# Attention of an audio tower: shorter lags between a quad's steps, the end of attention written out, the first loads reordered

### What is the reference?

```python
def reference(x, ...):                      # x: 64 clips x 375 frames x 128
    # tokens: patches of 16 frames, stride 8 -> 46 tokens a clip (the clips are padded with zeros)
    tokens = jnp.einsum('bnpd,edp->bne', patches, Wr) + b
    h = tokens
    # attention: 8 heads of 16, softmax over the clip's 46 tokens
    h = h + _L0_attn_ref(_layernorm(h, axis=-1), w_qkv, w_out, b_out)
    # 64 experts, all computed for every token; weights of the top 42, others 0
    logits = x @ router_w + router_b        # x = _layernorm(h)
    top_w, top_idx = jax.lax.top_k(jax.nn.softmax(logits, axis=-1), 42)
    top_w = jax.nn.softmax(top_w, axis=-1)
    comb = jnp.zeros((N, E)).at[..., top_idx].set(top_w)
    hid = jax.nn.gelu(jnp.einsum('td,edh->teh', xt, w1) + b1, approximate=False)   # 128 -> 256
    y = jnp.einsum('teh,ehd->ted', hid, w2) + b2
    return h + jnp.einsum('ted,te->td', y, comb)
```

### What was edited?

- In the embedding turns each step of a quad comes earlier: scores and softmax of quad t-3 in the turn of its projections, flip, weighing, output projection and residual of t-4. The second norm and routing of group g come two turns earlier (from 2g+6), and all groups' router weights are transposed in one bank (2).
- The seven turns behind the embedding are replaced by a list for each engine. In it the flips use banks 6 and 7, the second norms of groups 5 and 7 bank 5, and the last three groups' norm buffers lie in `xn`. The router weights of the last two groups are transposed behind the expert network's first and second six matmul blocks.
- Start: the clearing of the frame buffer is cut to its padding and done by VectorE, the identity is made first, half of the first frames is issued by ScalarE's queue, and the second group's frames are asked for before the expert weights. The transpose of `b1` moves to turn 1.

The diff, cut to its core (ScalarE's and GpSimd's lists, which follow the same order, are left out):

```diff
+        def norm_buffers(g):
+
+            at, of = (free_at, gflat) if g <= LAST_MIXED else (g % 2 * 3 * GN, xn)
+            return [of[:, at + k * GN:at + (k + 1) * GN] for k in range(3)]
...
-        LN_BANK, TOKEN_BANK = 4, 5
+        LN_BANK, TOKEN_BANK, COMB_BANK = 4, 5, 2
+
+        def norm_bank(g):
+
+            return 5 if g in (GROUPS - 3, GROUPS - 1) else LN_BANK
+
+        def flip_bank(i, j):
+
+            return 6 + j if i >= EMBED_TURNS - 4 else j
+
...
+        COMBINED = {(0, 1): GROUPS - 2, (1, 1): GROUPS - 1}
...
-            at, pos = {"centre": (8, 4), "square": (9, 0), "variance": (9, 0), "eps": (9, 0), "invert": (9, 0),
-                       "spread": (9, 2), "scaled": (9, 2), "x_hi": (9, 3), "x_lo": (9, 4), "logits": (9, 3),
-                       "q0": (9, 3), "exp": (9, 4), "q1": (10, 0), "q2": (10, 2), "gates": (10, 3), "q3": (11, 1), "cw": (11, 4)}[what]
-            return 2 * g + at, pos
...
+        NORM_AT = {"centre": (6, 4), "square": (7, 0), "variance": (7, 0), "eps": (7, 0), "invert": (7, 0),
+                   "spread": (7, 2), "scaled": (7, 2), "x_hi": (7, 3), "x_lo": (7, 4), "logits": (7, 3),
+                   "q0": (7, 3), "exp": (7, 4), "q1": (8, 0), "q2": (8, 1), "gates": (8, 2), "q3": (9, 0), "cw": (9, 3),
+                   "combine": (11, 3)}
...
+            for p in range(0, GP, 2):
+                frames(sp, 0, p)
...
+            for p in range(GP):
+                sp.wait_ge(s_xt, 2 * p + 2)
+                frames(sp, 1, p)
             for e in range(2):
                 weights(e, e)
-            with sp.Fori(1, GROUPS) as g:
+            with sp.Fori(2, GROUPS) as g:
...
-            pool.memset(gflat[:, 0:GP * STRIDE * D], 0.0).then_inc(s_xzero, 1)
+            pool.memset(ident[:, :], 0.0).then_inc(s_ident, 1)
+            pool.wait_ge(s_ident, 1)
+            pool.affine_select(out=ident[:, :], in_=ident[:, :], compare_op=ALU.not_equal, fill=1.0, base=0,
+                               pattern=[[-1, P]], channel_multiplier=1).then_inc(s_ident, 1)
...
+                if i:
+                    pool.wait_ge(at_s["s"], i)
...
-                if i >= 3:
-                    pe.wait_ge(at_s["res"], i - 2)
+                if i >= 2:
+                    pe.wait_ge(at_s["res"], min(i - 1, QUADS - 3))
+                if i >= 9:
+                    pe.wait_ge(r_s["ct"], min((i - 7) // 2, LAST_MIXED - 1))
...
-                if i >= 2:
-                    pe.wait_ge(at_s["pt"], i - 1)
+                if 1 <= i <= QUADS - 4:
+                    pe.wait_ge(at_s["pt"], i)
...
-                pe.wait_ge(at_s["sub"], min(i + 2, QUADS))
+                if i > QUADS - 4:
+                    pe.wait_ge(at_s["pt"], i)
                 for j in range(2):
                     for c in range(4):
                         m = 2 * (c % 2)
-                        mm = pe.transpose(PT_PS[j][:, c, :], prob[:, i % 2, c // 2, j, m:m + 2, :], ident[:, :])
+                        mm = pe.transpose(ps[:, flip_bank(i, j), c * P:(c + 1) * P], prob[:, i % 2, c // 2, j, m:m + 2, :], ident[:, :])
                 mm.then_inc(at_s["t"], 1)
...
+                    if pos == 0 and quad(t, 3) is not None:
+                        project_in(t - 3)
+                    if pos == 0 and first_norm(t) is not None:
+                        first_centre(first_norm(t))
+                    for g in due(t, pos, "variance"):
+                        second_variance(g)
+                    if pos == 1 and quad(t, 4) is not None:
+                        flip(t - 4)
                     if pos == 1 and first_norm(t) is not None:
-                        variance(first_norm(t), ln)
+                        variance(first_norm(t), ln, LN_BANK, sq)
+                    for g in due(t, pos, "spread"):
+                        second_spread(g)
+                    if pos == 2 and quad(t, 4) is not None:
+                        weigh(t - 4)
+                    if pos == 2 and quad(t, 3) is not None:
+                        scores(t - 3)
                     if pos == 3 and first_norm(t) is not None:
-                        spread(first_norm(t), ln)
-                    for g in due(t, pos, "variance"):
-                        variance(g, l2)
-                    for g in due(t, pos, "spread"):
-                        spread(g, l2)
+                        spread(first_norm(t), ln, LN_BANK, diag)
+                    if pos == 3 and quad(t, 4) is not None:
+                        project_out(t - 4)
                     for g in due(t, pos, "logits"):
                         logits(g)
+                    for g in due(t, pos, "combine"):
+                        combine(g, t - 2)
                     for g in due(t, pos, "centre"):
                         second_centre(g)
-                    if pos == 2 and quad(t, 5) is not None:
-                        flip(t - 5)
-                    if pos == 3 and quad(t, 5) is not None:
-                        weigh(t - 5)
-                    if pos == 4 and quad(t, 5) is not None:
-                        project_out(t - 5)
                     if pos < 4:
                         unit(t, pos)
-                for g in COMBINED.get(t, ()):
-                    if t == EMBED_TURNS + 1:
-                        pe.wait_ge(s_b1, 1)
-                    combine(g, COMB_BANK[g])
+
+            Z = GROUPS - 1
+            project_in(QUADS - 3)
+            first_centre(Z)
+            second_centre(Z - 2)
+            variance(Z, ln, LN_BANK, sq)
+            flip(QUADS - 4)
+            second_variance(Z - 2)
+            scores(QUADS - 3)
+            weigh(QUADS - 4)
+            spread(Z, ln, LN_BANK, diag)
+            project_out(QUADS - 4)
+            second_spread(Z - 2)
+            project_in(QUADS - 2)
+            logits(Z - 2)
+            flip(QUADS - 3)
+            project_in(QUADS - 1)
+            scores(QUADS - 2)
+            weigh(QUADS - 3)
+            project_out(QUADS - 3)
+            combine(Z - 4)
+            second_centre(Z - 1)
+            flip(QUADS - 2)
+            scores(QUADS - 1)
+            weigh(QUADS - 2)
+            second_variance(Z - 1)
+            project_out(QUADS - 2)
+            combine(Z - 3)
+            second_spread(Z - 1)
+            logits(Z - 1)
+            flip(QUADS - 1)
+            weigh(QUADS - 1)
+            project_out(QUADS - 1)
+            second_centre(Z)
+            second_variance(Z)
+            combine(Z - 2)
+            second_spread(Z)
+            logits(Z)
...
-            pe.wait_ge(r_s["ct"], GROUPS - 2)
-            combine(GROUPS - 2, COMB_BANK[GROUPS - 2])
             for j in range(2):
                 for t in range(NB):
                     up(j * NB, t, (0, j), j or t >= 2)
-                    if (j, t) == LAST_COMBINED:
-                        combine(GROUPS - 1, COMB_BANK[GROUPS - 1])
+                    if (j, t) in COMBINED:
+                        combine(COMBINED[j, t])
...
         def _(act):
+            act.wait_ge(s_xzero, 1)
+            for p in range(1, GP, 2):
+                frames(act, 0, p)
...
+            dve.memset(xin[64:96, :, (T - N * STRIDE) * D:], 0.0).then_inc(s_xzero, 1)
...
                         for g in due(t, pos, f"q{q}"):
                             route(g, q)
-                    if pos < 4 and embedded(t) is not None and embedded(t)[0] + 1 < GROUPS:
+                    for g in due(t, pos, "eps"):
+                        second_eps(g)
+                    if pos == 1 and first_norm(t) is not None:
+                        plus_eps(first_norm(t), 0, ln)
+                    for g in due(t, pos, "scaled"):
+                        second_normal(g)
+                    if pos == 2 and quad(t, 3) is not None:
+                        shift(t - 3)
+                    if pos == 3 and first_norm(t) is not None:
+                        first_normal(first_norm(t))
+                    if pos == 3 and quad(t, 4) is not None:
+                        residual(t - 4)
+                    if pos < 4 and embedded(t)[0] + 1 < GROUPS:
                         frames_lo(embedded(t)[0] + 1, embedded(t)[1] + pos)
+
+            dve.wait_ge(s_b1, 1)
+            hidden_biases(0, 0)
+            Z = GROUPS - 1
+            total(QUADS - 4)
+            route(Z - 3, 1)
+            plus_eps(Z, 0, ln)
+            route(Z - 3, 2)
+            second_eps(Z - 2)
+            first_normal(Z)
+            shift(QUADS - 3)
+            residual(QUADS - 4)
+            second_normal(Z - 2)
+            route(Z - 3, 3)
+            total(QUADS - 3)
+            route(Z - 2, 0)
+            shift(QUADS - 2)
+            route(Z - 2, 1)
+            total(QUADS - 2)
+            residual(QUADS - 3)
+            shift(QUADS - 1)
+            route(Z - 2, 2)
+            total(QUADS - 1)
+            residual(QUADS - 2)
+            second_eps(Z - 1)
+            route(Z - 2, 3)
+            second_normal(Z - 1)
+            residual(QUADS - 1)
```

(163 more changed lines are left out.)

190 lines of the change are left out of this document (80 added, 110 removed).

### What did one profiled run look like?

One profiled execution on the slowest core, in us unless ns is written; L12 is line 12 of the kernel. 1 busy time (PEld: TensorE's weight loads), 2 busy tenths in 40 slices (PEclk: granted clock), 3 DMA queues, 4 the chain that ended last, 5 costly groups with the idle time before them and its releaser, 6 DMA issues.

```text
span 1329.1 us, 21737 instructions
## 1 busy us (share of the span) xinstructions
PE 1272.7 (96%) x6828; PEld 1050.7 (79%) x6828; DVE 1108.8 (83%) x1349; ACT 949.9 (71%) x1437; POOL 331.4 (25%) x296
## 2 busy tenths in 40 slices
PE   5999998669999999999999999999999999999998
PEld 4888875447888888888888888888888888888886
DVE  3456765548999999999999999999999999999997
ACT  2455543347878888787878887878788887888786
POOL 3234433311222222222222222222222222222220
PEclk8999997659999999999999999999999999999999
DMA  5322100043333333333333333333233333333321
GB/s 171 98 71 66 29 1 1 1 122 104 111 107 107 107 107 107 107 107 111 118 116 123 116 107 107 107 107 107 107 107 107 112 121 117 122 114 107 107 99 46
DMA packets 44850, 129.69 MB, mean 98 GB/s; under 512 B 4818, under 2 KB 32786, under 8 KB 36754
## 3 DMA queue, kind: packets, MB, share of 16 engines
q1 hardware_dynamic: 44818, 129.26, 29.7%
HBM read 126.98 MB, written 2.26 MB: 97 GB/s over the span
## 4 chain that ended last, share of the span: by engine, by line
PE 92%; DVE 3%; ACT 2%; SPq 1%; issue 1%; POOL 1%; DMA 0%; DVEq 0%; ACTq 0%; POOLq 0%
PE ps L689 13%; PE ps L679 13%; PE ps L678 13%; PE ps L680 13%; PE ps L691 13%; PE ps L690 13%; PE ps L488 2%; PE ps L472 1%; PE ps L489 1%; PE ps L490 1%; PE ps L544 1%; PE ps L561 1%; PE ps L496 1%; PE ps L572 1%; PE ps L510 1%
## 5 line engine op out<-in xcount | busy, mean ns | idle before, releaser
L869 ACT ACTIVATE gbuf<-ps,b_col 128x512 f32<-128x512 f32 (+1 forms) x768 | 511.8, 666 | 200.6 <-PE ps L680 200.3
L1066 DVE TENSOR_TENSOR gbuf<-gbuf,cbuf 128x1024 f32<-128x1024 f32 (+1 forms) x384 | 511.5, 1332 | 73.2 <-ACT gbuf L869 62.6
L1073 DVE TENSOR_TENSOR parts_lo<-gbuf,parts_hi 128x1024 fp32r<-128x1024 f32 (+1 forms) x384 | 475.1, 1237 | 6.1 <-ACT parts_hi L878 6.1
L878 ACT ACTIVATE parts_hi<-gbuf 128x1024 fp32r<-128x1024 f32 (+1 forms) x384 | 390.3, 1017 | 4.0 <-DVE gbuf L1066 4.0
L689 PE MATMUL ps<-parts_lo,w_hi 128*128 128x512 f32 (+1 forms) x768 | 299.6, 390 | 0.7 <-DVE parts_lo L1073 0.7
L679 PE MATMUL ps<-x_hi,w_lo 128*128 128x512 f32 (+1 forms) x768 | 295.0, 384 | 0.0
L680 PE MATMUL ps<-x_hi,w_hi 128*128 128x512 f32 (+1 forms) x768 | 294.5, 383 | 0.0
L678 PE MATMUL ps<-x_lo,w_hi 128*128 128x512 f32 (+1 forms) x768 | 294.0, 383 | 0.1
L691 PE MATMUL ps<-parts_hi,w_hi 128*128 128x512 f32 (+1 forms) x768 | 293.5, 382 | 0.0
L690 PE MATMUL ps<-parts_hi,w_lo 128*128 128x512 f32 (+1 forms) x768 | 293.0, 382 | 0.0
L379 POOL TENSOR_TENSOR pool_tick<-eps_cols 128x1 f32<-128x1 f32 x62 | 12.0, 193 | 768.1 <-PE ps L691 768.1
(11 more groups left out here) (125 smaller groups left out, 885.6 us busy)
## 6 DMA issues: line engine op xcount, KB each, us to landing
cbuf<-comb_scratch SPq DMA_DIRECT2D x62, 1472.0 KB, 6.4
w_raw<-in_L_ffn_w SPq DMA_DIRECT2D x128, 128.0 KB, 5.9
gbuf<-in_x SPq DMA_DIRECT2D x32, 256.0 KB
gbuf<-in_x SPq DMA_DIRECT2D x32, 112.0 KB
cbuf<-comb_scratch SPq DMA_DIRECT2D x4, 512.0 KB, 4.7
out_y<-cbuf SPq DMA_DIRECT2D x5, 256.0 KB, 2.8
W_raw<-in_L_tok_W SPq DMA_DIRECT2D x1, 1024.0 KB, 4.9
cbuf<-comb_scratch SPq DMA_DIRECT2D x2, 448.0 KB, 4.5
```

What stands on the lines that cost most here:

```text
L869: act.activation(gbuf[:, gs, s:s + m], ps[:, 6 + t % 2, 0:m], ACT.Gelu, bias=b1_col[:, b, :]).then_inc(gelu_done, 1)
L878: act.activation(g_hi[:, gs, s:s + n], gbuf[:, gs, s:s + n], ACT.Copy).then_inc(hi_done, 1)
L1066: dve.tensor_tensor(gbuf[:, gs, s:s + n], gbuf[:, gs, s:s + n], cbuf[:, cs, s:s + n], ALU.mult).then_inc(mul_done, 1)
L1073: dve.tensor_tensor(g_lo[:, gs, s:s + n], gbuf[:, gs, s:s + n], g_hi[:, gs, s:s + n].bitcast(F32), ALU.subtract).then_inc(lo_done, 1)
```

### How fast was the old version?

| | us |
|---|---|
| median of 3 runs (lowest to highest) | 1331.72 (1330.38 to 1333.28) |
| profiled execution, its own time | 1330.83 |
| span of its profile | 1329.1 |
| busy PE / DVE / ACT / POOL | 1272.7 / 1108.8 / 949.9 / 331.4 |

### What did the forecast say?

TensorE was taken to bound the embedding, and latency of dependent steps, stretched by the low clock, the attention tail. Embedding +7, tail -30 and start -4 summed to -27 us, so 1304.5 us, range 1291 to 1319 us.

### What happened to the run time?

Change in run time: -1.8%.

The changed kernel takes 1308.13 us (median of 4 runs, 1307.52 to 1308.6) against 1331.36 us before (4 runs): ratio 0.9824, 95% interval 0.9806 to 0.9841, 23.2 us less.

The account below looks back on a forecast made before the run.

Parts of the forecast that it names:

- The start, forecast at -4 us: Before the first embedding matmuls: the 3.51 us clearing goes and the second group's frames are asked for earlier, minus 4 us.
- The embedding stretch, forecast at +7 us: In the full embedding stretch: moved work costs about 5 us at full clock, new stalls 2 us, plus 7.
- The tail, forecast at -30 us: Attention's end up to the expert network: less TensorE work and idle, from 91 to about 61 us, minus 30.
- Written-out lists: In the tail: written-out order with own banks overlaps quads, norms and routing; idle about 8 us instead of 29.6.
- Own banks and buffers: In the tail: own banks, with the written-out order, permit overlap; idle estimated at 8 us instead of 29.6.
- The first expert: Behind the tail: part of the 1,039 us from the first up-projection to the end, which stay.
- The rest: Behind the first expert, to the end: part of the 1,039 us from the first up-projection on, which stay.
- The way to the other side: Embedding and tail: 16 embedding turns stall TensorE about 2 us each, the tail likewise; 1336 us; chance of slower 0.07.

### Why was the prediction right, and where its terms were off?

The forecast was 1304.5 us from 1331.7; the kernel takes 1308.13 us, 23.2 us less than before, where 27 were forecast (27 from 1331.7 is 1304.7; 1304.5 was written). The direction was right, and so was that shorter lags take work out of the tail. But of the 30 us forecast for the tail some 22 were idle time that the written-out order and its own banks were to remove, and of those two the order cost time and the banks brought nothing that can be measured. That the sum came within 4 us is in part luck: the embedding was forecast 7.5 us too dear and the gain in the tail 9.5 us too large, and the two nearly cancel. The main cause of the gain is that each step of a quad, and each group's second norm, comes a turn or two earlier, so that less work is left when the embedding ends. With these shorter lags and the start, no lists and no banks of their own, the kernel took 1300.7 us, and with the start alone 1327.6 us: 27 us by the lags and what moved with them (places within a turn, and the transposes of one group's router weights, 2 us of wait and work ahead of the first up-projection). The last quad's residual, ahead of those transposes, came 26.7 us earlier. The tail between the last embedding matmul and the first up-projection fell from 86.4 to 59.0 us between these two, 16.2 us of it work of TensorE that is gone and 11.2 us idle.

- **The start, forecast at -4 us, gave 4.8 us** at the first embedding matmul (23.4 to 18.6 us), and 5 to 6 us by itself (ratio 0.9955, interval 0.9935 to 0.9974). Right.
- **The embedding stretch, forecast at +7 us (5 of moved work, 2 of stalls), changed by -0.5 us.** This step failed. 89 more matmuls did run in it, 3.1 us of busy TensorE, but the stretch was not full: it had 4.6 us of idle, 3.6 of them waits of the router's logits for VectorE, and 1.0 us was left. With the start alone these waits stayed at 3.6 us, with the turn loop run on they were gone as in the changed kernel. So the shorter lags with their new places removed stalls where new ones were feared.
- **The tail, forecast at -30 us, gave -20.5 us.** This term was mis-sized in both of its parts. TensorE's work was to shrink by 8 us and shrank by 14.0. Its idle was to go from 29.6 to 8 us because the written-out order was to let everything overlap; it went from 26.8 to 20.3 us. The end point was also misread: the first up-projection ran at 283.9 us before; the one just before 290.5 us was the third, behind a wait for router weights. Measured up to the third in both kernels the tail went from 90.7 to 70.8 us, -19.9.
- **Written-out lists were credited with overlap, and cost 9 to 11 us instead.** With the turn loop simply run on the kernel took 1299.1 us (ratio 0.9743 against 0.9824, intervals apart). The lists did gain 2.3 us between the last quad's residual and the first up-projection (11.1 against 13.4 us), but the first expert gave 2.0 of them back, and the quads came later. One misplaced pair of steps accounts for most of the loss. GpSimd scales quad 13's probabilities only behind quad 14's key mask, a low part and gates, and VectorE sums them only behind a round of routing. TensorE stands 3.4 us in front of the flip. With the sum and the scaling moved ahead, and nothing else, the kernel took 1301.9 us (ratio 0.9773): 6 to 7 us back, and not told apart from the turn loop, as the intervals overlap.
- **Own banks and buffers were credited too, and are worth nothing that can be measured** where the turn loop runs on: 1299.1 us with them, 1300.7 us without, intervals overlapping. In the written-out lists they weren't tried alone.
- **The first expert was forecast unchanged and took 2.1 us more.** The first two up-projections do run without the routing, as forecast, but the wait moved: before, TensorE waited 2.8 us for GpSimd's router weights behind the first two, now 3.3 us for ScalarE's GELU, which stands in its list behind the last group's gates and a table load of 1.28 us, and 0.7 us for VectorE, which waits for the last router weights to pass through DRAM (2.75 and 4.03 us). With the turn loop run on the first expert took 24.9 us, as before, so the 2.1 us belong to the lists. The rest, also forecast unchanged, is 1.5 us longer (1021.9 against 1020.4); in the other runs' profiles it takes 1020.7 to 1021.9 us, 1021.5 us where only the start was changed, so it isn't tied to the change of the tail; its cause stays open.
- **The way to the other side** (stalls of 2 us in each embedding turn, 1336 us) did not come about in the embedding; a wrong place in the list did cost, but in the tail and once.

The tail's clock almost doubled the price of a wait. In the changed kernel TensorE is busy 3.22 of the 6.8 us ahead of the flip of quad 13, and in the 10.2 us behind it the granted clock is 0.67; the flip takes 1.97 us. With the scaling moved TensorE is busy 6.61 of 7.0 us, the clock is 1.00 and the same flip takes 1.09 us. Of the 6.1 us by which quad 13's residual came earlier, 3.5 are the earlier start of the flip and 2.4 the faster work from there to the weighing (4.0 us instead of 6.3). That is how 3.4 us of waiting came to more than 6 us. The Trainium skill, page "TensorE: Matmul & The Clock Gate", section "Part 1: The HAM clock gate", says that the clock has two levels, half and full, and that activity releases the throttle; by that, the trace agrees: the last 11 us of the tail show a granted clock of 0.50, and stretches in between are mixtures of the two.

What is left of idle in the tail is probably latency of the last quads and the last norm across the engines; no run shows that directly. With 4.9 of VectorE's 37.0 us taken out, by searching the top 42 in fewer tokens, the last quad's residual came only 2.1 us earlier.

### What carries over to other kernels?

When a pipeline with lags ends, shorten the lags first and let the loop run on; write its end out by hand only against that version, and compare where each engine's list puts the pieces on the longest chain. In a list that an engine runs in order, a piece that another engine waits for goes ahead of pieces that nobody waits for yet; the timeline shows the offender as the instructions between a ready input and its start. Before blaming or moving a neighbour, follow what it feeds: delaying quad 15's projections brought quad 13's residual 1.6 us earlier and quad 15's 3.6 us later, because GpSimd's list held quad 14's scaling behind the mask that these projections feed.

### What did the runs show of the hardware?

The granted clock alone does not tell how fast matmuls run just after the start. In the changed kernel, of the first embedding matmuls

```profile
19.06 0.51 PE L505 MATMUL ps<-parts_hi,x_lo 128*128 128x368 f32 x1
19.37 0.51 PE L506 MATMUL ps<-parts_hi,x_hi 128*128 128x368 f32 x1
```

one follows the other every 0.31 us, although the clock of this stretch is 1.00:

```profile
18.61:22.80 4.19, 4.19 (x18) 4.11 (x18) 1.10 (x2) 0.97 (x2) 0.00 (x0) 1.00 0.79 223
```

From about 23 us on the same form starts every 0.17 us. In the kernel before the first embedding matmuls, from 23.43 us on, also start every 0.31 us, from about 26.7 us on every 0.17 us, and there the clock shows it:

```profile
23.43:27.60 4.17, 4.17 (x21) 4.06 (x20) 1.10 (x2) 0.97 (x2) 0.00 (x0) 0.62 0.56 147
```

Over the first 10.6 us of the embedding it runs 67 matmuls at a mean clock of 0.85, the changed kernel 65 at 1.00; so the dip that the clock showed before cost nothing that the changed kernel won back. Why the granted clock and the pace differ stays open.

A switch of ScalarE from the gates' exponential to GELU shows 1.28 us on the chain. The Trainium skill, page "ScalarE: Activation LUTs", section "What ACT_TABLE_LOAD costs", gives about 1283 ns for the load itself; the trace agrees.
